# A transformer block on one core: scores on tiles of 32 rows, three steps moved off VectorE, and the high part of h rounded by GpSimd

## Chip, core and metric

One core of one Trainium2 chip runs the whole program. The metric is the device time of one execution in microseconds (us). Names of engines: PE is the matrix engine (PEld its weight loads), DVE is VectorE, ACT is ScalarE, POOL is GpSimd, SP is SyncE, which here only issues DMAs.

## What is computed

`x` is 128 sequences of 32 tokens of 128 features, `c` is one vector of 128 features for each sequence. 16 heads of 8 features, feed-forward width 512, all in 32-bit floats.

```python
ada = (c @ W_ada + b_ada)[:, None, :]
shift1, scale1, gate1, shift2, scale2, gate2 = split(ada, 6)
h = layernorm(x) * (1.0 + scale1) + shift1
Q, K, V = h @ Wq + bq, h @ Wk + bk, h @ Wv + bv         # (B, 32, 16, 8)
attn = softmax(einsum('bqhd,bkhd->bhqk', Q, K) / sqrt(8))
x = x + gate1 * (einsum('bhqk,bkhd->bqhd', attn, V) @ Wo + bo)
h = layernorm(x) * (1.0 + scale2) + shift2
return x + gate2 * (gelu(h @ W1 + b1) @ W2 + b2)
```

## The kernel before

**Tiling.** Four sequences of 32 tokens fill the 128 partitions. Four such groups make a tile of T = 512 columns, and NS = 8 tiles (t = 0 to 7) hold the input. `x_sb` holds all of `x`. Each tile passes two units: unit u = t prepares h for attention, unit u = t + 8 prepares h for the feed-forward part. Attention works on pairs n = 0 to 15, two for each tile.

**A unit.** DVE takes mean and variance (`group_stats`, `finish_stats`, whose last step `var` adds the epsilon). POOL computes `rstd` with a power (`rstd_of`), subtracts the mean and multiplies by `rstd` (`normalize`). PE transposes the result into a bank (`xn_transposes`). The scale is multiplied in by DVE (`scale_h`), or, for the units in `COPIED` (3, 4 and 5), ACT copies the bank (`copy_h`) and POOL multiplies. POOL adds the shift (`shift`), ACT rounds the high part to the reduced type of the matrix products (`high_of_h`), and POOL computes the low part as a difference (`low_of_h`). Products by `split_product` use both parts in three matmuls.

**Attention.** The keys are masked and spread by DMAs into `kexp`, where a block of rows holds only its own heads, so that a product over many rows gives the scores of single heads. `RT` = 2 row tiles of 64 rows with HR = 8 heads each; a call of `scores(n)` makes 2 x 4 x RT products into the two banks of `ps_s`. DVE takes the maximum over the keys and subtracts it (`max_of`, `less`), ACT takes the exponential (`exps`), PE transposes the probabilities in two parts of four (`prob_transposes`), ACT copies them out (`take_probT`), PE multiplies with the values (`values`), DVE normalizes (`normalize_heads`). Then the attention is transposed (`attn_transposes`), copied (`take_attnT`), multiplied by Wo (`out_project`), gated (`gate1`), transposed back (`branch_transposes`) and added to `x` (`add_attention`).

**Order.** Every engine runs a queue written out by hand, with semaphores between the queues and none within a queue to reorder it. `attend(t)` of each engine is one round of the attention loop; `feed(t)` is one round of the feed-forward part. In round t the scores of pairs 2t and 2t+1 are treated, unit t + 2 is prepared, and POOL normalizes unit t + 3. One 8-bank accumulation memory is shared: `ps_s` two banks, and `ps_p`, `ps_o`, `ps_x`, `ps_k`, `ps_q`, `ps_b` one bank each. `ps_b` serves the transposes of attention, the product by Wo and the branch in turn; `ps_x` serves the transposes of `xn` alone.

Two weight differences of the feed-forward part (`w1_lo`, `w2_lo`) are computed by POOL in round 6, and PE waits for them in round 7 (`up(0, 0)`).

Of the kernel before, what the change touches and what calls it, by code (L numbers as in the profile page):

```python
# [12 lines left out]
def dit_block(nc, x, cond, W_ada, b_ada, Wq, bq, Wk, bk, Wv, bv, Wo, bo, W1, b1, W2, b2, out):  # L13
# [18 lines left out]
    RT = 2  # L32
# [9 lines left out]
    with ExitStack() as ctx:  # L42
# [113 lines left out]
        def pair_heads(tile):  # L156
            return tile[:, :].rearrange("p (h k) -> p h k", k=N)
# [13 lines left out]
        COPIED = (3, 4, 5)  # L171
        K0_DVE = 3
# [16 lines left out]
        def _(sp):  # L189
# [25 lines left out]
            def expand_k(t):  # L215
                p = t % 2
                if t > 1:
                    sp.wait_ge(s_ps, 2 * t - 2)
                else:
                    sp.wait_ge(kexp_zero, 5)  # L220
# [39 lines left out]
        def _(pool):  # L260
# [19 lines left out]
            pool.memset(kexp[1][:, 4, :], 0.0).then_inc(kexp_zero, 1)  # L280
# [30 lines left out]
            def shift(u):  # L311
                h = per_batch(hT[u % 2][:, :])
                if u in COPIED:
                    pool.wait_ge(h_raw, u - 2)
                    pool.tensor_tensor(h, h, ada(SCALE1, u), ALU.mult).then_inc(h_scaled, 1)  # L315
# [3 lines left out]
            def low_of_h(u):  # L319
                pool.wait_ge(hhi_ready, u - 1)  # L320
# [20 lines left out]

            second_h()
# [52 lines left out]
        def _(pe):  # L395
            def xn_transposes(u):
                pe.wait_ge(xn_ready, u)
                if u > 1:
                    pe.wait_ge(h_scaled, u - 1)
                for j in range(SB):  # L400
                    c = slice(j * P, (j + 1) * P)
                    last = nc.tensor.transpose(ps_x[:, c], xn[u % 2][:, c], ident[:, :])  # L402
# [11 lines left out]
            def project_k(t):  # L414
                if t == 2:
                    pe.wait_ge(wlo_ready, 1)
                    pe.wait_ge(vx_ready, 2)
# [3 lines left out]
            def project_q(t):  # L421
                if t == 2:
                    pe.wait_ge(wlo_ready, 2)
                pe.wait_ge(vx_ready, t)
# [33 lines left out]
            def prob_transposes(n, j):  # L458
                pe.wait_ge(prob_ready, n + 1)
                if n or j:  # L460
                    pe.wait_ge(probT_ready, 2 * n + j)
                for g in range(HQ):
                    o = g // 2 * T + j * HR * N + g % 2 * P
# [3 lines left out]
            def values(n):  # L467
# [4 lines left out]
                if n:  # L472
                    pe.wait_ge(attn_ready, n)
                for j in range(2):
# [9 lines left out]
            def attn_transposes(t):  # L484
                pe.wait_ge(attn_ready, 2 * t + 2)
                if t:
                    pe.wait_ge(x2_ready, t)
                else:
                    pe.wait_ge(obias_ready, 1)
                for j in range(SB):  # L490
                    last = nc.tensor.transpose(ps_b[:, j * P:(j + 1) * P], attn[t % 2][:, j, :], ident[:, :])
                last.then_inc(attnT_ps, 1)

            def out_project(t):
                pe.wait_ge(attnT_ready, t + 1)
                nc.tensor.matmul(ps_b[:, :], wo_sb[:, :], attnT[:, :], start=True, stop=True).then_inc(wo_ps, 1)  # L496

            def branch_transposes(t):
                pe.wait_ge(z_ready, t + 1)
                for j in range(SB):  # L500
                    c = slice(j * P, (j + 1) * P)
                    last = nc.tensor.transpose(ps_b[:, c], zT[:, c], ident[:, :])
# [21 lines left out]
            def branch2_transposes(t):  # L524
# [32 lines left out]
            nc.tensor.transpose(ps_b[:, 0:P], cond_sb[:, :], ident[:, :]).then_inc(setupT_ready, 1)  # L557
# [8 lines left out]
            first_transposes(ps_x, 0)  # L566
# [17 lines left out]
            product(ps_b[:, 0:HALF], wq_sb, hT[0][:, SECOND], q0_ps)  # L584
            pe.wait_ge(wv_ready, 1)
            pe.wait_ge(biasT_ready, 2)
            product(ps_o[:, :], wv_sb, hT[0][:, :], v_ps)
            pe.wait_ge(h_ready, 1)
            pe.wait_ge(k0_act, 2)
            product(ps_k[:, :], wk_sb, hT[1][:, :], k_ps)  # L590
            scores(1)
            product(ps_q[:, :], wq_sb, hT[1][:, :], q_ps)
            pe.wait_ge(k_ready, 1)
            product(ps_k[:, :], wv_sb, hT[1][:, :], v_ps)
# [4 lines left out]
            pe.wait_ge(q_act, 1)  # L599
            for r in (GATE1, SHIFT2, SCALE2, GATE2):  # L600
                last = condition(r, ps_b[:, (r - GATE1) * B:(r - GATE1 + 1) * B])
# [3 lines left out]

            def out_bias():
                pe.wait_ge(wo_in, 16)
                pe.wait_ge(ada_ready, 2)
                nc.tensor.matmul(ps_b[:, 0:1], wo_sb[:, :], biasT[:, V_B:V_B + 1],
                                 start=True, stop=True).then_inc(obias_ps, 1)  # L610

            def attend(t):
# [6 lines left out]
                if t == 1:  # L619
                    project_k(2)  # L620
                    out_bias()
                if t + 1 < NS:
                    project_q(t + 1)
                else:
                    pe.wait_ge(ff_wlo_ready, 2)
                    pe.wait_ge(k_ready, NS - 1)
# [11 lines left out]
                if t + 1 == NS:  # L638
                    pe.wait_ge(vx_ready, NS)
# [10 lines left out]
            branch_transposes(NS - 2)  # L650
            pe.wait_ge(dif_ready, PAIRS)
            up(0, 2)
            prob_transposes(PAIRS - 1, 1)
# [36 lines left out]
            for i, bank in enumerate((ps_b, ps_x)):  # L690
# [11 lines left out]
        def _(act):  # L702
# [27 lines left out]
            def take_conditions():  # L730
                act.wait_ge(ada_ps, 2)
                act.wait_ge(scale2_ready, 1)
                for r in (GATE1, SHIFT2, SCALE2, GATE2):
                    bias = scale2_bias[:, :] if r == SCALE2 else biasT[:, ADA_B + r:ADA_B + r + 1]
                    last = nc.scalar.activation(adaT[:, r, :], ps_b[:, (r - GATE1) * B:(r - GATE1 + 1) * B],
# [3 lines left out]
            def copy_h(u):  # L739
# [5 lines left out]
                nc.scalar.activation(hT[u % 2][:, :], ps_x[:, :], ACT.Copy).then_inc(h_raw, 1)  # L745
# [21 lines left out]
            def take_attnT(t):  # L767
# [3 lines left out]
                nc.scalar.activation(attnT[:, :], ps_b[:, :], ACT.Copy).then_inc(attnT_ready, 1)  # L771

            def high_of_h(u):
                act.wait_ge(h_ready, u)
                if u >= NS + 2:
                    act.wait_ge(ff_ps, (u - NS - 2) * FC + FC)
                elif u > 3:
                    act.wait_ge(v_ps, u - 1)
# [15 lines left out]
            nc.scalar.activation(condT[:, :], ps_b[:, 0:P], ACT.Copy).then_inc(condT_ready, 1)  # L794
# [13 lines left out]
            clear_k(slice(5, 6))  # L808
# [8 lines left out]
            early_q(qT[0][:, SECOND], ps_b[:, 0:HALF])  # L817
# [368 lines left out]
```

## Time and profile before

| | |
|---|---|
| median of 3 runs | 160.56 us (160.42 to 162.34) |
| profiled execution | 160.12 us, of which the span of the profile is 158.2 us |
| ACT busy | 113.8 us (72%) in 186 instructions |
| POOL busy | 100.6 us (64%) in 104 instructions |
| granted clock of PE, mean over the span | 0.997 |
| DMA | 11.82 MB in 13542 packets |
| chain of work that ended last | PE 46%, POOL 21%, DVE 12%, issue 9%, ACT 7% |

The span runs from the first to the last instruction. A busy time counts the union of an engine's instructions; matmuls are pipelined, so that a row's duration reaches beyond the start of the next one, and the cost of a group of matmuls on PE's queue is read from start to start. The chain is followed back from the last instruction to whatever released it.

### The profile page before, as it was taken

The page shows a single profiled execution, that of the slowest core. Times are in us where ns is not written, and L with a number is a line of the kernel's source. Part 1 is how long each engine was busy: PE and PEld are TensorE (multiplying, and loading weights), DVE is VectorE, ACT ScalarE, POOL GpSimd, SP SyncE. Part 2 cuts the span into 40 slices and gives each one's busy share as a digit, 9 for nine tenths or more (in the row PEclk, how much of TensorE's full clock was granted, in tenths as well). Part 3 has the DMA queues.
Part 4 walks back from the last instruction along what each step waited for, and adds up shares of the span by engine and source line. Part 5 has one row for each costly group of instructions (what it writes and reads, how often), then busy time and mean ns, then how long its engine had stood idle before and what let it go on. Part 6 is the DMA issues. An engine that isn't in the chain of part 4 may idle for free.

```text
span 158.2 us, 5414 instructions
## 1 busy us (share of the span) xinstructions
PE 144.0 (91%) x2135; PEld 104.2 (66%) x2135; DVE 138.3 (87%) x316; ACT 113.8 (72%) x186; POOL 100.6 (64%) x104
## 2 busy tenths in 40 slices
PE   5967889798989899999999989799999999999992
PEld 5743366466757667676675746587788688878861
DVE  4997999689999899999999999899998996747863
ACT  1879766575695876757977358789597968688950
POOL 8689995573582690842907958979239798945100
PEclk9999999999999999999999999999999999999998
DMA  4950353263645465455445300000021020202213
GB/s 139 268 175 2 82 130 75 47 159 82 107 112 108 75 141 87 81 139 87 75 82 92 77 23 2 0 6 0 0 66 56 15 66 0 66 0 70 66 42 90
DMA packets 13542, 11.82 MB, mean 75 GB/s; under 512 B 1855, under 2 KB 11342, under 8 KB 13518
## 3 DMA queue, kind: packets, MB, share of 16 engines
q1 hardware_dynamic: 12158, 10.24, 29.5%
q10 hardware_dynamic: 1360, 1.25, 2.9%
q8 instruction: 17, 0.28, 0.8%
q14 instruction: 7, 0.06, 0.1%
HBM read 3.35 MB, written 2.10 MB: 34 GB/s over the span
## 4 chain that ended last, share of the span: by engine, by line
PE 46%; POOL 21%; DVE 12%; issue 9%; ACT 7%; DMA 2%; ACTq 2%; DVEq 0%
PE ps_p L464 6%; PE ps_s L454 6%; POOL hT L317 5%; PE ps_o L478 4%; POOL rstd L273 4%; POOL h_lo L321 3%; POOL xn L305 3%; DVE smax L920 3%; POOL xn L299 3%; PE ps_b L496 3%; ACT probT L765 2%; PE ps_k L412 2%; PE ps_p L518 2%; DMA x_sb<-in_x_dram 2%; PE ps_x L402 2%
## 5 line engine op out<-in xcount | busy, mean ns | idle before, releaser
L765 ACT ACTIVATE probT<-ps_p 128x512 f32<-128x512 f32 x32 | 19.1, 596 | 18.1 <-PE ps_p L464 18.1
L969 DVE TENSOR_TENSOR hid_lo<-hid,hid_hi 128x512 fp32r<-128x512 f32 x32 | 24.9, 782 | 7.7 <-ACT hid L791 7.6
L317 POOL TENSOR_TENSOR hT<-hT,adaT 128x512 f32<-128x512 f32 x15 | 17.4, 1159 | 20.8 <-DVE hT L904 20.6
L321 POOL TENSOR_TENSOR h_lo<-hT,h_hi 128x512 fp32r<-128x512 f32 x14 | 18.3, 1307 | 11.3 <-ACT h_hi L779 11.3
L464 PE MATMUL ps_p<-ident,prob 128*128 128x128 f32 x128 | 20.4, 282 | 2.9 <-ACT probT L765 2.9
L464 PEld LDWEIGHTS ps_p<-ident,prob 128*128 128x128 f32 x128 | 13.6, 140 | 12.4 <-issue 10.8
L920 DVE TENSOR_REDUCE smax<-ps_s 128x32 f32<-128x1024 f32 x16 | 19.5, 1218 | 2.3 <-PE ps_s L454 2.2
L454 PE MATMUL ps_s<-kexp,qT 64*32 64x256 f32 x512 | 18.1, 382 | 3.0 <-issue 1.2
L927 DVE TENSOR_TENSOR sdif<-ps_s,smax 128x1024 f32<-128x1024 f32 x16 | 19.6, 1222 | 0.5
L273 POOL TENSOR_TENSOR rstd<-var,minus_half 128x4 f32<-128x4 f32 (+1 forms) x17 | 18.1, 1062 | 0.8 <-DVE var L1003 0.4
L305 POOL TENSOR_TENSOR xn<-xn,rstd 128x512 f32<-128x512 f32 x15 | 17.0, 1135 | 1.1
L759 ACT ACTIVATE prob<-sdif 128x1024 f32<-128x1024 f32 x16 | 16.9, 1058 | 0.3 <-DVE sdif L927 0.3
L478 PEld LDWEIGHTS ps_o<-vexp,probT 128*32 128x32 f32 x1024 | 10.6, 109 | 8.9 <-issue 6.8
L299 POOL TENSOR_TENSOR xn<-x_sb,mv 128x512 f32<-128x512 f32 x15 | 16.3, 1087 | 0.0
L779 ACT ACTIVATE h_hi<-hT 128x512 fp32r<-128x512 f32 x14 | 8.9, 634 | 9.7 <-POOL hT L317 7.7
L884 DVE BATCH_NORM_STATS2 bn<-x_sb 128x6 f32<-128x128 f32 x64 | 14.0, 274 | 0.4 <-DMA x_sb<-in_x_dram 0.4
L454 PEld LDWEIGHTS ps_s<-kexp,qT 64*32 64x32 f32 x512 | 8.2, 106 | 7.0 <-issue 3.5
L478 PE MATMUL ps_o<-vexp,probT 128*32 128x36 f32 x1024 | 12.4, 199 | 0.0
L790 ACT ACTIVATE hid_hi<-ps_s,biasT 128x512 fp32r<-128x512 f32 x16 | 11.0, 689 | 0.9 <-PE ps_s L412 0.8
L791 ACT ACTIVATE hid<-ps_s,biasT 128x512 f32<-128x512 f32 x16 | 11.1, 692 | 0.0
L315 POOL TENSOR_TENSOR hT<-hT,adaT 128x512 f32<-128x512 f32 x3 | 3.2, 1053 | 9.8 <-ACT hT L745 9.8
L402 PE MATMUL ps_x<-ident,xn 128*128 128x128 f32 x60 | 9.0, 273 | 0.4 <-POOL xn L305 0.4
(170 smaller groups left out, 357.7 us busy)
## 6 DMA issues: line engine op xcount, KB each, us to landing
kexp<-kTm SPq DMA_DIRECT2D x49, 64.0 KB, 2.4
vexp<-vx SPq DMA_DIRECT2D x32, 72.0 KB, 2.4
x_sb<-in_x_dram SPq DMA_DIRECT2D x7, 256.0 KB, 4.3
out_dram<-x_sb SPq DMA_DIRECT2D x7, 256.0 KB, 2.3
w_sb<-in_L_cond_W_dram SPq DMA_DIRECT2D x2, 256.0 KB, 3.3
kexp<-kTm ACTq DMA_DIRECT2D x7, 64.0 KB, 2.6
x_sb<-in_x_dram SPq DMA_DIRECT2D x2, 128.0 KB, 2.8
wada_sb<-in_L_cond_W_ada_dram ACTq DMA_DIRECT2D x1, 256.0 KB, 4.4
```

The costliest lines, as they stand in the source:

```text
L273: pool.tensor_tensor(rstd[:, c], var[:, c], minus_half[:, 0:c.stop - c.start], ALU.pow).then_inc(rstd_ready, 1)
L299: pool.tensor_tensor(xn3, x3, along_features(mv[:, c, 0]), ALU.subtract).then_inc(xn_sub, 1)
L305: pool.tensor_tensor(xn3, xn3, along_features(rstd[:, c]), ALU.mult).then_inc(xn_ready, 1)
L317: pool.tensor_tensor(h, h, ada(SHIFT2 if u >= NS else SHIFT1, u % NS), ALU.add).then_inc(h_ready, 1)
L321: pool.tensor_tensor(h_lo[u % 2][:, :], hT[u % 2][:, :], h_hi[u % 2][:, :], ALU.subtract).then_inc(hlo_ready, 1)
L454: last = nc.tensor.matmul(ps_s[b * N:(b + 1) * N, o:o + HR * N], qT[p][rows, q], kexp[p][rows, :, q], start=True, stop=True)
L464: last = nc.tensor.transpose(ps_p[:, g * P:(g + 1) * P], prob[n % 2][:, o:o + P], ident[:, :])
L478: last = nc.tensor.matmul(ps_o[b * N:(b + 1) * N, o:o + Q4 * VW], probT[n % 2][:, j, g * P + b * N:g * P + (b + 1) * N], vexp[p][:, :, ((n ...
L765: nc.scalar.activation(probT[n % 2][:, j, :], ps_p[:, :], ACT.Copy).then_inc(probT_ready, 1)
L920: nc.vector.tensor_reduce(smax[n % 2][:, :], pair_heads(ps_s), axis=AX.X, op=ALU.max).then_inc(max_ready, 1)
L927: nc.vector.tensor_tensor(pair_heads(sdif[n % 2]), pair_heads(ps_s), smax[n % 2][:, :].unsqueeze(2).to_broadcast([P, 2 * H, N]), ALU.subtr ...
L969: nc.vector.tensor_tensor(hid_lo[:, c, :], hid[:, c, :], hid_hi[:, c, :], ALU.subtract).then_inc(hid_lo_ready, 1)
```

## The change

The row tiles become four of 32 rows, with HR = 4 heads each, so `scores(n)` makes 2 x 4 x 4 products of half the columns, and `ps_s` takes four banks, of which each is filled by half. The layout of `sdif` and `prob` keeps its size and is ordered by row tile. `kexp` shrinks to four slots, and fewer slots have to be cleared.

Four banks for the scores leave four others: `ps_p`, `ps_o`, `ps_k`, `ps_q`. The transposes of `xn` go to `ps_k` (`ps_q` for u = 3) in the attention rounds, those of the branch to `ps_o`, those of attention to `ps_k`, the product by Wo to `ps_p`; in the last rounds and in the feed-forward part two banks of the scores serve (`late_x`, `late_b`). PE gets the waits that this sharing needs.

Off DVE go: the multiply by the scale for units 6 to 9 (`COPIED` is now 3 to 9; ACT copies, POOL multiplies), the step `var` for the units from 5 on (POOL, ahead of `rstd`), and the two products for `kbias` (POOL). Of the first keys DVE places one head instead of three. POOL also rounds the high part of h for u below 10, in `low_of_h`, where ACT did it. The bias of the output product is computed ahead of the rounds, ACT takes the conditions before round 1, and `add_attention(t-2)` stands between `max_of(n)` and `less(n)`. `branch_transposes(6)` moves behind `up(0, 2)`.

```diff
-    RT = 2
+    RT = 4
-        ps_s = pb("ps_s", 2)
+        ps_s = pb("ps_s", RT)
         ps_p, ps_o = pb("ps_p"), pb("ps_o")
-        ps_x, ps_k, ps_q = pb("ps_x"), pb("ps_k"), pb("ps_q")
-        ps_b = pb("ps_b")
-        ps_ff = [ps_k[:, :], ps_q[:, :], ps_s[:, 0:T], ps_s[:, T:2 * T]]
+        ps_k, ps_q = pb("ps_k"), pb("ps_q")
+        s_banks = [ps_s[:, r * T:(r + 1) * T] for r in range(RT)]
+        ps_ff = [ps_q[:, :], ps_k[:, :], s_banks[0], s_banks[1]]
+        late_x, late_b = s_banks[2], s_banks[3]
...
-        COPIED = (3, 4, 5)
-        K0_DVE = 3
+        COPIED = range(3, NS + 2)
+        K0_DVE = 1
...
             def rstd_units(*units):
                 for u in units:
-                    rstd_of(groups_of(u % NS), u + 2)
+                    c = groups_of(u % NS)
+                    if u > 4:
+                        pool.wait_ge(mv_ready, u + 2)
+                        pool.wait_ge(var_ready, u + 1)
+                        pool.tensor_scalar(var[:, c], mv[:, c, 1], EPS, None, ALU.add).then_inc(var_ready, 1)
+                    rstd_of(c, u + 2)
...
             def low_of_h(u):
+                if u < NS + 2:
+                    pool.wait_ge(h_ready, u)
+                    if u > 3:
+                        pool.wait_ge(v_ps, min(u - 1, NS))
+                    pool.tensor_copy(h_hi[u % 2][:, :], hT[u % 2][:, :]).then_inc(hhi_ready, 1)
                 pool.wait_ge(hhi_ready, u - 1)
...
             def xn_transposes(u):
+                if u == 1:
+                    pe.wait_ge(k0_act, 2)
+                elif u == 2:
+                    pe.wait_ge(k_ready, 1)
+                elif u == 3:
+                    pe.wait_ge(ada_ready, 2)
+                elif u < NS + 2:
+                    pe.wait_ge(k_ready, min(u - 1, NS - 1))
+                    pe.wait_ge(attnT_ready, u - 3)
...
             def prob_transposes(n, j):
+                if n % 2 and j == 0 and n > 1:
+                    pe.wait_ge(z_ready, (n - 1) // 2)
                 for g in range(HQ):
-                    o = g // 2 * T + j * HR * N + g % 2 * P
+                    o = (2 * g + j) * HR * N
...
             def values(n):
+                if n % 2 and 1 < n < PAIRS - 1:
+                    pe.wait_ge(x2_ready, n // 2)
...
             def out_project(t):
                 pe.wait_ge(attnT_ready, t + 1)
-                nc.tensor.matmul(ps_b[:, :], wo_sb[:, :], attnT[:, :], start=True, stop=True).then_inc(wo_ps, 1)
+                if t < NS - 1:
+                    pe.wait_ge(probT_ready, 4 * t + 6)
+                nc.tensor.matmul(out_bank(t), wo_sb[:, :], attnT[:, :], start=True, stop=True).then_inc(wo_ps, 1)
...
             def branch_transposes(t):
                 pe.wait_ge(z_ready, t + 1)
+                if t < NS - 2:
+                    pe.wait_ge(attn_ready, 2 * t + 3)
...
             def attend(t):
                 n = 2 * t
                 take_probT(n - 1, 0)
-                if t == 1:
-                    take_conditions()
+                copy_h(t + 2)
                 take_probT(n - 1, 1)
-                if t + 2 in COPIED:
-                    copy_h(t + 2)
                 exps(n)
...
-                high_of_h(t + 2)
...
             def attend(t):
                 n = 2 * t
-                less_max(n)
+                max_of(n)
                 if t > 1:
                     add_attention(t - 2)
-                if t + 2 not in COPIED:
-                    scale_h(t + 2)
+                less(n)
```

## Rows read from the trace of the kernel before

**Rows 1.** The profile page, section 1: engine, busy us, share of span, instructions.
```profile
PE 144.0 (91%) x2135; PEld 104.2 (66%) x2135; DVE 138.3 (87%) x316; ACT 113.8 (72%) x186; POOL 100.6 (64%) x104
```

**Rows 2.** Busy times in stretches between the `smax` of even pairs: A:B length, busy (instructions).
```profile
24.75:38.45 13.70, 12.31 (x282) 8.52 (x269) 11.71 (x26) 9.05 (x17) 7.72 (x8) 1.00 0.40 90
38.45:48.75 10.30, 9.55 (x227) 6.57 (x228) 9.81 (x22) 7.38 (x12) 6.42 (x6) 1.00 0.57 111
48.75:59.32 10.57, 10.10 (x233) 7.00 (x232) 9.79 (x21) 7.69 (x12) 6.41 (x6) 1.00 0.56 106
69.46:79.59 10.13, 10.13 (x233) 6.98 (x233) 9.93 (x22) 7.81 (x13) 5.37 (x5) 1.00 0.49 84
```

**Rows 3.** The timeline of round 5: start us, duration us, engine, line, operation, tiles, count.
```profile
70.70 1.22 DVE L927 TENSOR_TENSOR sdif<-ps_s,smax 128x1024 f32<-128x1024 f32 x1
...
71.85 0.68 DVE L974 TENSOR_TENSOR x_sb<-ps_b,x_sb 128x512 f32<-128x512 f32 x1
71.96 1.06 ACT L759 ACTIVATE prob<-sdif 128x1024 f32<-128x1024 f32 x1
...
72.44 0.68 DVE L904 TENSOR_TENSOR hT<-ps_x,adaT 128x512 f32<-128x512 f32 x1
...
73.75 0.66 PE L464 MATMUL ps_p<-ident,prob 128*128 128x128 f32 x4
...
74.70 0.48 PE L409 MATMUL ps_q<-h_hi,wv_lo 128*128 128x512 f32 x1
...
75.55 0.63 PE L464 MATMUL ps_p<-ident,prob 128*128 128x128 f32 x4
...
75.93 0.49 PE L409 MATMUL ps_k<-h_hi,wk_lo 128*128 128x512 f32 x1
...
76.21 0.60 ACT L765 ACTIVATE probT<-ps_p 128x512 f32<-128x512 f32 x1 [0.32 <-PE ps_p L464]
...
76.73 1.02 PE L496 MATMUL ps_b<-attnT,wo_sb 128*128 128x512 f32 x2
...
77.68 0.77 PE L478 MATMUL ps_o<-vexp,probT 128*32 128x36 f32 x64
...
78.38 1.09 PE L454 MATMUL ps_s<-kexp,qT 64*32 64x256 f32 x32
...
79.40 0.66 PE L464 MATMUL ps_p<-ident,prob 128*128 128x128 f32 x4
79.59 1.22 DVE L920 TENSOR_REDUCE smax<-ps_s 128x32 f32<-128x1024 f32 x1
```

**Rows 4.** The timeline of round 1, with idle time before an instruction in brackets.
```profile
29.55 2.10 ACTq L184 DMA_DIRECT2D kexp<-kTm  x3
...
31.45 0.62 PE L454 MATMUL ps_s<-kexp,qT 64*32 64x256 f32 x2 [0.91 <-issue]
...
32.69 0.60 ACT L765 ACTIVATE probT<-ps_p 128x512 f32<-128x512 f32 x1
...
36.41 0.75 DVE L896 TENSOR_SCALAR var<-mv 128x4 f32<-128x4 f32 x1
```

**Rows 5.** The timeline of POOL before the rounds: its small and its one-input operations.
```profile
3.65 0.53 POOL L280 MEMSET kexp<- 128x512 f32 x1
...
12.89 0.29 POOL L325 CAST wq_hi<-wq_sb 128x128 fp32r<-128x128 f32 x1
...
18.60 0.22 POOL L353 TENSOR_SCALAR scale_bias<-biasT 128x1 f32<-128x1 f32 x1
```

**Rows 6.** The timeline of ACT and POOL in the feed-forward part.
```profile
137.32 1.49 POOL L317 TENSOR_TENSOR hT<-hT,adaT 128x512 f32<-128x512 f32 x1
138.85 0.63 ACT L779 ACTIVATE h_hi<-hT 128x512 fp32r<-128x512 f32 x1 [1.74 <-POOL hT L317]
```

**Rows 7.** The profile page, section 3: DMA queue, packets, MB, share of 16 engines.
```profile
q8 instruction: 17, 0.28, 0.8%
```

More of the change, by code:

```diff
@@ L340, in second_h @@
                 pool.tensor_tensor(h, h, add, ALU.add).then_inc(h0b_ready, 1)
+            pool.wait_ge(biasT_ready, 1)
+            pool.wait_ge(kmask_ready, 2)
+            pool.tensor_scalar(kbias[:, :], kmask[:, :], biasT[:, K_B:K_B + 1], None, ALU.mult).then_inc(kbias_ready, 1)
+            pool.tensor_scalar(kbias2[:, :], kmask2[:, :], biasT[:, K_B:K_B + 1], None, ALU.mult).then_inc(kbias_ready, 1)
             second_h()
@@ L416, in project_k @@
                     pe.wait_ge(wlo_ready, 1)
-                    pe.wait_ge(vx_ready, 2)
+                    pe.wait_ge(h_scaled, 2)
+                else:
+                    pe.wait_ge(attnT_ready, t - 2)
                 pe.wait_ge(k_ready, t - 1)
@@ L423, in project_q @@
                     pe.wait_ge(wlo_ready, 2)
+                    pe.wait_ge(h_raw, 1)
                 pe.wait_ge(vx_ready, t)
@@ L485, in attn_transposes @@
                 pe.wait_ge(attn_ready, 2 * t + 2)
-                if t:
+                if t < NS - 1:
+                    pe.wait_ge(k_ready, min(t + 2, NS - 1))
+                    pe.wait_ge(h_raw, t + 1)
+                else:
                     pe.wait_ge(x2_ready, t)
-                else:
-                    pe.wait_ge(obias_ready, 1)
                 for j in range(SB):
-                    last = nc.tensor.transpose(ps_b[:, j * P:(j + 1) * P], attn[t % 2][:, j, :], ident[:, :])
+                    last = nc.tensor.transpose(attn_bank(t)[:, j * P:(j + 1) * P], attn[t % 2][:, j, :], ident[:, :])
                 last.then_inc(attnT_ps, 1)
@@ L604, in _ @@
             values(0)
[L606 to L610, printed above, removed]
             def attend(t):
@@ L638, in attend @@
                 if t + 1 == NS:
-                    pe.wait_ge(vx_ready, NS)
+                    pe.wait_ge(attnT_ready, NS - 1)
                     up(0, 1)
@@ L744, in copy_h @@
                     act.wait_ge(hlo_ready, u - 3)
-                nc.scalar.activation(hT[u % 2][:, :], ps_x[:, :], ACT.Copy).then_inc(h_raw, 1)
+                nc.scalar.activation(hT[u % 2][:, :], x_bank(u), ACT.Copy).then_inc(h_raw, 1)
             def take_q(t):
@@ L829, in _ @@
             exps(1)
-            high_of_h(2)
+            take_conditions()
             def attend(t):
@@ L894, in finish_stats @@
                 last.then_inc(mv_ready, 1)
-                dve.wait_ge(mv_ready, u + 2)
-                nc.vector.tensor_scalar(var[:, c], mv[:, c, 1], EPS, None, ALU.add).then_inc(var_ready, 1)
+                if u < 5:
+                    dve.wait_ge(mv_ready, u + 2)
+                    nc.vector.tensor_scalar(var[:, c], mv[:, c, 1], EPS, None, ALU.add).then_inc(var_ready, 1)
             def scale_h(u):
@@ L1059, in _ @@
             v_blocks(0)
+            dve.wait_ge(biasT_ready, 2)
+            dve.wait_ge(obias_ps, 1)
+            nc.vector.tensor_tensor(obias[:, :], ps_q[:, 0:1], biasT[:, O_B:O_B + 1], ALU.add).then_inc(obias_ready, 1)
             less(0)
```

108 lines of the change are left out of this document (56 added, 52 removed).

## Prediction

> **What bounds the kernel now.** The profiled execution took 160.12 us: 158.2 us of span and 1.9 us around it. The median of the runs shown is 160.56 us, 0.3% above it. I sum against 160.12.
>
> I read the busy times first. PE and DVE are both busy about nine tenths of the span [rows 1], so neither can be dismissed as cover. Next I cut the span by rounds of the attention loop, from one `smax` of an even pair to the next. A round with u = t+2 in 6 to 9 takes 10.13 us, with PE busy for all of it and DVE for 9.93. A round with u = 4 or 5 takes 10.30 and 10.57, and the first takes 13.70 [rows 2]. Last I followed one round instruction by instruction [rows 3]. DVE goes from one start to the next without a gap, so in these rounds DVE ends last. PE trails by nothing: its `scores` end just as DVE comes for them. Two loops of almost equal length share the round, and taking work off DVE alone would leave the PE loop of about 10 us.
>
> **Scores on 32-row tiles.** Before, one call issues 32 PE instructions of 256 columns and the next group starts 1.02 us after it (78.38 to 79.40). After, it issues 64 instructions of 128 columns, on 16 tiles instead of 8. Bounds: if twice as many tiles stream half the columns, the call costs half, 0.51. If the issue of 64 instructions decides, the nearest row is `values`, also 64 instructions on narrow tiles: 0.70 (77.68 to 78.38), and 0.08 more for the longer stream of the last one, 0.78. I take 0.68, next to the `values` row, since the count of instructions is the same; a call saves 0.34 and at worst 0.24.
> The Trainium skill (TensorE: Matmul & The Clock Gate, section "Wait — 56ns, not 53.3ns?") says that starts of matmuls never come closer than about 25 ns, however few their columns. By that rule 64 of them would cost 1.6 us and the call would become 0.58 us slower; the 64 of `values` follow each other at 11 ns in this trace, so the rule does not hold here.
>
> **Steps off VectorE.** `scale_h` for u = 6 to 9 goes to ACT (copy) and POOL (multiply). It costs DVE 0.60 from start to start a round (as 71.85 to 72.44 for its neighbour). The `var` step costs DVE about 0.15 where it runs free. Where a POOL operation is in flight it took 0.75 (36.41) [rows 4]. Together DVE's round falls to about 9.3 us. The two `kbias` steps leave DVE in the prologue for an idle stretch of POOL; I cost them at nothing, since POOL stands waiting for `second_h` there (0.2 each, if that cover were gone). With HR = 4 ACT places 7 half-heads of `kexp` instead of 13 and clears fewer slots, which shortens ACT's queue but not the start: PE and DVE wait there for POOL's first `xn`.
>
> **High part of h on POOL.** No row shows a 128x512 cast on POOL. Below is the memset of the same size, 0.53; above is four times the 128-column cast, 4 x 0.29 = 1.16 [rows 5]. I take 0.7, because part of the 0.29 is fixed. `var` on POOL is priced by the small tensor_scalar, 0.22, and 0.3 with its wait. POOL's round: 5.37 busy as before [rows 2], plus 1.05 for the multiply (the rounds where it already stands show 6.42), 0.7 and 0.22, which makes 7.3 of a round under 10. Followed as a loop (transposes of `xn`, copy, multiply, shift, cast, low, var, rstd, the two of `xn`, and back to the transposes) I get 9.2 us, so it is covered by 0.7 us; if the cast costs 1.16 the cover is 0.2. On ACT the cast goes (0.6) and the copy comes (0.6), but ACT no longer waits for POOL's shift with `take_probT(n, 0)` queued behind. That wait is what made the rounds with u = 4, 5 slower than 10.13.
>
> **The new round.** Banks are now shared, and `add_attention` stands ahead of `less`, because `values(n-1)` waits for it. That puts 0.60 into the path max, add, less, exp, transposes. From `smax(n)`: 1.24 to add_attention, 0.60 to `sdif`, 1.26 to `prob` (70.70 to 71.96), 1.21 to the transposes (1.06 and 0.15), 0.95 over two groups of transposes to `project_v` (73.75 to 74.70), 0.80 for it (as 75.93 to 76.73 for `project_k`), 0.66 to the ACT copy (75.55 to 76.21), then 0.65 to `out_project`, which now waits for this copy since it writes `ps_p`. Then 0.95 and 0.70 (76.73, 77.68, 78.38), the new 0.68, and 0.19 to the next `smax` (79.40 to 79.59) [rows 3]. Sum 9.89 us. The other half's PE loop (two transposes and two copies, values, scores) ends at about 4.1 us from `smax(n)` and so before the transposes of `prob(n)` at 4.3: only one of the two faster `scores` of a round lies on the path. The other waits (`h_raw`, `k_ready`, `attnT_ready`, `z_ready`, `attn_ready`) are met 0.2 us or more ahead. The tightest is `xn_transposes` behind `mask_k`; behind it on PE stand the second transposes of prob.
>
> **The sum.** Rounds with u = 6 to 8: 3 x 0.25 = 0.75. Rounds u = 4, 5: 0.41 + 0.68 = 1.1. The half round to `smax(15)`: 0.15, since there the wait for POOL's `w1_lo` stays.
> The start up to the third even pair is the largest term. `take_probT(2, 0)` stands at 32.69, behind three DMA issues of ACT (2.10 us) that wait for DVE's `mask_k2`, and behind `high_of_h(3)` [rows 4]. With the conditions taken earlier and the cast gone I follow it to 31.75. From there: 0.75, 0.66, 0.65, 0.95, 0.70, 0.68, 0.19 give `smax(4)` at 36.3. It stood at 38.45, as PE did `project_v` first and DVE's blocked `var` delayed the gate. Gain 2.1.
> Together 4.1 us up to the last `smax`. Given back: in the feed-forward part POOL is the chain (ACT's `h_hi` waits 1.74 us for its shift) [rows 6], and two `var` steps now stand in it ahead of `rstd`: 2 x 0.33 = 0.66. Branch transposes behind `up(0, 2)`: 0.1. For PE's instruction fetch (below) I set aside 0.3. Net 3.0 us: 160.12 - 3.0 = 157.1, and 157.5 if taken from the median. I forecast 157.2 us.
>
> **Rivals.**
> (1) Scores do not get faster, because row tiles of one column group take turns. Against it: 8 tiles of two row groups already share 1.02 us. It would take back 0.34 nine times: 160.3 us.
> (2) The start gives little. PE's second `scores(3)` waited 0.91 for nothing that is shown, and the keys for `scores(4)` are issued no earlier than `mask_k2` allows; if that landing decides, half of 2.1 stays away, 158.3, and with all of it 159.3.
> (3) Slower than before: PE's code. PE's instruction queue moved 17 blocks of 16 KB [rows 7] for its 4270 instructions [rows 1]; the change adds 64 a pair, 1024 in all, thus 4 blocks, in the stretch with the most DMA. A late block cost 0.91 us at 31.45 [rows 4]. Three and a half such stalls on the path take the whole gain; from seven or eight the kernel is over 2% slower, 163.8. Against it: rounds with u = 6 to 8 lose nothing in fetch now. With four stalls, 160.8.
> (4) POOL becomes the bound: with the cast at 1.16 and every operation stretched as in the feed-forward part (a shift takes 1.49 there against 1.05), its loop reaches about 11.3 us and six rounds lose 1.4 each: 165.6. Against it: five operations in 5.37 us are unstretched [rows 2].
> (5) Instructions on narrow tiles start no closer than the 32 do now, 1.02 / 32 = 32 ns: a call of 64 costs 2.04, 1.36 over my 0.68, nine times, 169.4 us. The 64 of `values` in 0.70 speak against it. (At the Trainium skill's 25 ns the estimate would be 165.5.)
>
> **Chances.** Forecast 0.58 (its own range 155.5 to 158.6), (1) 0.12, (2) 0.13, (3) 0.10, (4) 0.05, (5) 0.02. The range 155.3 to 160.8 leaves out the bad ends of (3), (4), (5) and a start that gains more than I followed. Over 2% faster means under 157.35, about the least that a measurement here can tell from no change; it takes two thirds of the forecast's mass and a little of (2): 0.43. Within 2%: 0.46. Slower: 0.11.
>
> **What would show it.** After the change `scores` should read 64 instructions with 0.6 to 0.78 us to the next group; rounds should be 9.9 us; PE or the path through `sdif`, not DVE, should end last, with DVE waiting at `smax(n+1)` or at `smax(n+2)`; POOL's cast should read 0.6 to 0.8 and `h_lo` should no longer wait for ACT before u = 10; `smax(4)` should stand near 36.3. A `scores` of 1.0, a gap of PE marked as issue in more than two rounds, or a round over 10.1 would make the prediction wrong.

## The result and the profile after

The changed kernel takes 168.07 us (median of 4, 167.49 to 169.37); the kernel before ran beside it at 160.49 us. The ratio is 1.050, 95% interval [1.047, 1.053]: 5% slower, outside the range of 155.3 to 160.8. Some executions of a kernel are slower than its others: medians here are of all executions, ratios and the comparisons drawn from them of the fast ones alone. The profiled execution has a span of 166.6 us, 8.4 us more than before.

First the page: section 1, the instruction queue of section 3, and two groups of section 5 (busy us, mean ns of one | idle before, and what ended it).

```profile
PE 147.0 (88%) x2647; PEld 109.9 (66%) x2647; DVE 132.7 (80%) x297; ACT 107.7 (65%) x174; POOL 113.0 (68%) x128
...
q8 instruction: 21, 0.34, 0.8%
...
L967 DVE TENSOR_REDUCE smax<-ps_s 128x32 f32<-128x1024 f32 x16 | 19.6, 1224 | 10.4 <-PE ps_s L500 9.8
L500 PE MATMUL ps_s<-kexp,qT 32*32 32x128 f32 x1024 | 18.9, 278 | 6.7 <-issue 5.9
```

The same two groups on the page of before:

```profile
L920 DVE TENSOR_REDUCE smax<-ps_s 128x32 f32<-128x1024 f32 x16 | 19.5, 1218 | 2.3 <-PE ps_s L454 2.2
L454 PE MATMUL ps_s<-kexp,qT 64*32 64x256 f32 x512 | 18.1, 382 | 3.0 <-issue 1.2
```

DVE is 5.6 us less busy than in [rows 1], as intended, and now waits 10.4 us for scores instead of 2.3. `scores` has twice the instructions and is no less busy. Its idle time grew by 3.7 us, and the part of it marked as issue from 1.2 to 5.9: there PE waited for nothing that the profile shows. The instruction queue moved 21 blocks in place of 17 [rows 7].

Next the busy times between the `smax` of even pairs, and around `smax(15)` at 101.93 (columns as in [rows 2]; PEclk 1.00 throughout):

```profile
25.61:40.15 14.54, 11.86 (x360) 8.52 (x357) 10.94 (x22) 7.24 (x12) 8.29 (x8) 1.00 0.36 83
40.15:50.34 10.19, 10.11 (x296) 7.64 (x295) 9.32 (x20) 7.33 (x11) 7.34 (x8) 1.00 0.54 103
50.34:60.61 10.27, 10.19 (x296) 7.72 (x297) 9.31 (x20) 7.33 (x11) 7.30 (x8) 1.00 0.52 103
60.61:74.11 13.50, 10.93 (x296) 7.59 (x297) 9.53 (x20) 7.29 (x11) 7.27 (x8) 1.00 0.46 89
74.11:84.37 10.26, 10.18 (x296) 7.61 (x297) 9.48 (x20) 8.11 (x13) 7.30 (x8) 1.00 0.48 83
84.37:94.66 10.29, 9.48 (x292) 7.17 (x292) 9.47 (x19) 6.26 (x10) 7.77 (x9) 1.00 0.47 81
94.66:101.93 7.27, 4.91 (x149) 3.77 (x150) 4.23 (x8) 2.79 (x4) 5.37 (x6) 1.00 0.08 18
101.93:166.60 64.67, 59.21 (x409) 45.34 (x407) 51.06 (x104) 47.54 (x78) 39.80 (x37) 1.00 0.12 34
```

The last two stretches before:

```profile
89.73:94.84 5.11, 4.32 (x115) 2.98 (x113) 4.77 (x9) 2.54 (x4) 3.31 (x3) 1.00 0.15 33
...
94.84:158.20 63.36, 58.34 (x409) 45.44 (x408) 51.46 (x109) 48.08 (x79) 38.79 (x31) 0.99 0.12 34
```

Four rounds read 10.19 to 10.29, like those of before. One reads 13.50, with PE busy for 10.93 of it. So most of the loss is not spread over the calls: it is +0.9 up to `smax(2)`, +0.8 in the first round, +3.4 in one round, +2.2 in the half round to `smax(15)` and +1.3 behind it; the other four rounds together differ by 0.1. PE's rows of the timeline in the long round, and DVE's for the wait behind it:

```profile
63.59 0.77 PE L532 MATMUL ps_o<-vexp,probT 128*32 128x36 f32 x64
64.29 0.94 PE L500 MATMUL ps_s<-kexp,qT 32*32 32x128 f32 x49
66.64 0.45 PE L500 MATMUL ps_s<-kexp,qT 32*32 32x128 f32 x15 [1.41 <-issue]
67.01 0.66 PE L514 MATMUL ps_p<-ident,prob 128*128 128x128 f32 x4
...
67.18 1.22 DVE L967 TENSOR_REDUCE smax<-ps_s 128x32 f32<-128x1024 f32 x1 [1.96 <-PE ps_s L500]
...
71.06 0.77 PE L532 MATMUL ps_o<-vexp,probT 128*32 128x36 f32 x64
71.76 0.47 PE L500 MATMUL ps_s<-kexp,qT 32*32 32x128 f32 x25
73.22 0.85 PE L500 MATMUL ps_s<-kexp,qT 32*32 32x128 f32 x39 [0.98 <-issue]
```

A call of `scores` stops after 49 of its 64 instructions and goes on 1.68 us later, start to start; the next stops after 25 for 1.25 us. No semaphore is waited for inside a call. I counted the records of PE's queue, that is matmuls, weight loads and semaphore instructions (5472 here, 4427 in the kernel before): every such gap stands within three records behind number 193 + 256k, the edge of a 16 KB block of PE's code. Up to the last `smax` the changed kernel has seven gaps of 0.3 us or more at such edges, 8.9 us together, five of them inside `scores` and one right behind it; the kernel before has two, 2.0 us ([rows 4] shows the one at 31.45). (In these sums a gap that stands between two groups counts without the ordinary step from one to the other.) The three stretches that hold them lost 6.4 us (0.8, 3.4 and 2.2), for 6.9 us more of gaps.

An undisturbed call in another round (PE's rows) shows the gain that did not come:

```profile
58.80 0.77 PE L532 MATMUL ps_o<-vexp,probT 128*32 128x36 f32 x64
59.50 1.07 PE L500 MATMUL ps_s<-kexp,qT 32*32 32x128 f32 x64
60.50 0.44 PE L514 MATMUL ps_p<-ident,prob 128*128 128x128 f32 x2
```

The call costs 1.00 us (59.50 to 60.50; 0.99 to 1.09 over all undisturbed calls), as much as the 1.02 of [rows 3]. POOL did what was forecast:

```profile
54.72 0.61 POOL L349 CAST h_hi<-hT 128x512 fp32r<-128x512 f32 x1
55.41 1.29 POOL L351 TENSOR_TENSOR h_lo<-hT,h_hi 128x512 fp32r<-128x512 f32 x1
56.67 0.23 POOL L302 TENSOR_SCALAR var<-mv 128x4 f32<-128x4 f32 x1
```

### The profile page after: what moved, and what is told of

Its sections match the earlier page's. It is cut to its first block, busy times and chain, and to the rows that moved or that the text cites. A ratio compares the mean times of both kernels' runs of the same rounds, so it can differ in the third digit from the quotient of the medians.

```text
span 166.6 us, 6464 instructions
## 1 busy us (share of the span) xinstructions
PE 147.0 (88%) x2647; PEld 109.9 (66%) x2647; DVE 132.7 (80%) x297; ACT 107.7 (65%) x174; POOL 113.0 (68%) x128
## 3 DMA queue, kind: packets, MB, share of 16 engines
q10 hardware_dynamic: 1360, 1.25, 2.9%
## 4 chain that ended last, share of the span: by engine, by line
PE 58%; POOL 17%; issue 9%; DVE 5%; ACT 4%; ACTq 2%; DMA 1%; SPq 1%; POOLq 0%
PE ps_s L500 10%; PE ps_p L514 9%; PE ps_o L532 7%; PE ps_p L553 4%; POOL hT L342 4%; POOL h_lo L351 3%; POOL xn L329 3%; POOL xn L323 3%; PE ps_q L455 2%; PE ps_q L452 2%; PE ps_q L453 2%; POOL rstd L293 2%; ACTq L204 2%; PE ps_o L561 2%; DVE hid_lo L1016 2%
## 5 line engine op out<-in xcount | busy, mean ns | idle before, releaser
L1016 DVE TENSOR_TENSOR hid_lo<-hid,hid_hi 128x512 fp32r<-128x512 f32 x32 | 26.4, 834 | 7.7 <-ACT hid L843 7.7
L967 DVE TENSOR_REDUCE smax<-ps_s 128x32 f32<-128x1024 f32 x16 | 19.6, 1224 | 10.4 <-PE ps_s L500 9.8
L500 PE MATMUL ps_s<-kexp,qT 32*32 32x128 f32 x1024 | 18.9, 278 | 6.7 <-issue 5.9
L342 POOL TENSOR_TENSOR hT<-hT,adaT 128x512 f32<-128x512 f32 x15 | 17.4, 1160 | 8.4 <-DVE hT L951 7.9
L339 POOL TENSOR_TENSOR hT<-hT,adaT 128x512 f32<-128x512 f32 x7 | 7.4, 1052 | 23.1 <-ACT hT L800 23.1
L500 PEld LDWEIGHTS ps_s<-kexp,qT 32*32 32x32 f32 x1024 | 12.8, 103 | 10.3 <-issue 8.9
L293 POOL TENSOR_TENSOR rstd<-var,minus_half 128x4 f32<-128x4 f32 (+1 forms) x17 | 17.5, 1031 | 1.9 <-DVE var L1050 0.9
L329 POOL TENSOR_TENSOR xn<-xn,rstd 128x512 f32<-128x512 f32 x15 | 16.3, 1086 | 1.1
L778 ACT ACTIVATE kTm<-ps_k,kbias,kmask 128x512 f32<-128x512 f32 x12 | 8.6, 775 | 2.1 <-PE ps_k L595 2.1
L553 PE MATMUL ps_p<-attnT,wo_sb 128*128 128x512 f32 x14 | 7.7, 630 | 1.2 <-ACT probT L820 0.8
```

The source lines that it names most:

```text
L293: pool.tensor_tensor(rstd[:, c], var[:, c], minus_half[:, 0:c.stop - c.start], ALU.pow).then_inc(rstd_ready, 1)
L329: pool.tensor_tensor(xn3, xn3, along_features(rstd[:, c]), ALU.mult).then_inc(xn_ready, 1)
L342: pool.tensor_tensor(h, h, ada(SHIFT2 if u >= NS else SHIFT1, u % NS), ALU.add).then_inc(h_ready, 1)
L500: last = nc.tensor.matmul(ps_s[b * N:(b + 1) * N, o:o + HR * N], qT[p][rows, q], kexp[p][rows, :, q], start=True, stop=True)
L967: nc.vector.tensor_reduce(head_stat(smax[n % 2]), score_heads(), axis=AX.X, op=ALU.max).then_inc(max_ready, 1)
L1016: nc.vector.tensor_tensor(hid_lo[:, c, :], hid[:, c, :], hid_hi[:, c, :], ALU.subtract).then_inc(hid_lo_ready, 1)
```

## The experiments

Theory: PE reaches the edges of its code blocks before the next block can be used. Rivals: the steps on POOL or the shared banks make the loss; or each narrow instruction does.

**The count alone, on the kernel before.**

```diff
+ for c in range(2):   # column halves of the same 64-row tile
+     matmul(ps_s[b*N:(b+1)*N, oc:oc + HR*N//2], qT[p][rows, q], kexp[p][rows, hc, q])
```

> The kernel before, with each matmul of scores cut into two column halves of 128 on the same 64-row tile: 64 instructions a call instead of 32, nothing else changed. Fetch theory: 1024 more PE instructions make four more code blocks, and gaps of PE marked as issue appear in four to six places; with 64 instructions at 16.7 ns or more a call takes 1.02 to 1.1 us: 164.5 us (163 to 167.5). Rival (the count alone costs nothing, it was the rest of the change): 160.5 to 161.5 us, with no more gaps than before.

170.65 us, ratio 1.064 [1.057, 1.070]. Windows and timeline of this run:

```profile
39.57:52.01 12.44, 11.14 (x296) 8.73 (x296) 9.52 (x21) 7.80 (x12) 6.40 (x6) 1.00 0.47 90
...
62.98:75.98 13.00, 11.30 (x297) 8.63 (x298) 10.27 (x21) 7.36 (x11) 5.36 (x5) 1.00 0.46 90
```

```profile
42.87 0.66 PE L456 MATMUL ps_s<-kexp,qT 64*32 64x128 f32 x17
44.83 1.32 PE L456 MATMUL ps_s<-kexp,qT 64*32 64x128 f32 x47 [1.30 <-issue]
46.08 0.65 PE L466 MATMUL ps_p<-ident,prob 128*128 128x128 f32 x4
```

Nothing else was changed, and eight gaps of 8.5 us together appear, again at edges 193 + 256k. That is 6.5 us more of gaps, where the span grew by 9.7. The time is above my range too, since I missed the price of a call: it now takes 1.38 to 1.42 us, not 1.02 to 1.1.

**The count taken back, on the changed kernel.**

```diff
-    RT = 4
+    RT = 2      # scores in two of the four banks
```

The keys go back to eight slots with it, with their clearing, and DVE places three heads of the first keys again; the shared banks, the steps off DVE and the cast stay.

> The changed kernel with only the scores put back on 64-row tiles in two banks (32 instructions of 256 columns a call); the shared banks, the steps off VectorE and the cast on POOL all stay. Fetch theory: the PE gaps marked as issue fall back to one or two, the calls of scores stay at 1.02 us, undisturbed rounds read 10.2 us: 160.5 us (159.3 to 161.8). Rival (the slowdown comes from the steps moved to POOL or from the order that the shared banks force): it stays above 164 us, with rounds over 11 us and gaps at the same places.

163.89 us, ratio 1.020 [1.015, 1.026]: 4.2 us faster than the changed kernel, but above my range. Two rounds, and the stretch from `smax(4)` to `smax(15)`:

```profile
41.35:51.59 10.24, 10.16 (x233) 7.02 (x233) 9.27 (x20) 7.34 (x11) 7.34 (x8) 1.00 0.53 102
51.59:61.83 10.24, 10.16 (x232) 7.15 (x232) 9.28 (x20) 7.34 (x11) 7.31 (x8) 1.00 0.59 108
...
41.35:98.00 56.65, 55.17 (x1269) 38.62 (x1269) 51.08 (x103) 39.17 (x59) 41.65 (x45) 1.00 0.49 91
```

That stretch takes 56.7 us, against 61.8 in the changed kernel and 56.4 in the kernel before. No gap is left at an edge (the longest step at one, 0.39 us, is as long in other rounds away from edges), and the queue moved 17 blocks. Behind `smax(15)` it is as slow as the changed kernel (64.4 us, where the kernel before took 63.4), and so is the start: `smax(0)` stands at 16.83 in place of 14.38. PE's transposes into `ps_k` waited there for ACT, which with eight slots places 13 half-heads of keys, the last 8 out of that bank, where four slots need 7 and 4. During that wait PE's granted clock fell to 0.50, the lower of its two levels (1.2 GHz), and it stayed there until 20.8. This makes the run a fair test of the rounds, but not of the start:

```profile
15.07 0.72 PEld L446 LDWEIGHTS ps_k<-ident,xn 128*128 128x128 f32 x4 [2.87 <-issue]
15.10 1.09 PE L446 MATMUL ps_k<-ident,xn 128*128 128x128 f32 x4 [2.42 <-ACT kexp L770]
```

```profile
14.00:20.80 6.80, 5.70 (x12) 3.02 (x12) 3.84 (x7) 2.37 (x5) 4.23 (x6) 0.50 0.01 3
```

**The edges moved: instructions added in PE's prologue.** The first on the changed kernel, the second on the kernel before.

```diff
+ for _ in range(40):   # 160 PE instructions
+     nc.tensor.matmul(ps_q[:, 0:1], ident[:, :], ident[:, 0:1])
```

> The changed kernel, with 40 matmuls of one column added in TensorE's idle prologue (160 PE instructions with their weight loads), which compute nothing that is used. They take no time that matters (about 1 us where PE waits for inputs), but every later PE instruction moves by 160 against the edges of the 256-instruction blocks in which PE's code comes. Fetch theory (the changed kernel's six gaps of 1.2 to 1.7 us stand at block edges that PE reaches too early): the edges move, the gaps change place, and from the times at which PE passed each instruction the shortfalls sum to 6.7 us in place of 9.4: 165.5 us (164.3 to 166.8). Rival (the gaps belong to waits of certain rounds, or each instruction has a price of its own): the gaps stay at the same lines and rounds and the time is 168.1 +- 0.5.

```diff
+ for _ in range(44):   # 176 PE instructions
+     nc.tensor.matmul(ps_q[0:32, 0:1], ident[0:32, 0:32], ident[0:32, 0:1])
```

> The kernel before, with 44 matmuls of 32 rows and one column in TensorE's idle prologue (176 PE instructions, about 2 us in which PE waits for inputs anyway), so that the block edges of PE's code fall elsewhere. Fetch theory: the two gaps of before (1.3 and 0.7 us) go, one of about 0.7 us appears near instruction 3089 of the old count; 159.7 us (158.9 to 160.9). Rival (the two gaps are other waits, or the padding is not free): both gaps stay at the same groups and the time is 160.4 us or up to 2 us above it.

Neither padding was hidden, so both times missed. The first took 185.42 us (1.156 [1.149, 1.164]): its 80 one-column matmuls on the full 128x128 array, each with its weight load, were busy for 17.1 us, 0.21 each. The second took 163.87 us (1.019 [1.017, 1.022]): its 88 on one 32x32 tile took 4.8 us, 0.055 each, and `smax(0)` came 4.4 us later. From `smax(0)` on they can still be compared. The first takes 152.2 us from there, like the changed kernel's 152.2; its gaps stand again at instructions 193 + 256k, which are now other points of the program (PE's rows of the timeline):

```profile
60.60 0.37 PE L500 MATMUL ps_s<-kexp,qT 32*32 32x128 f32 x2 [1.54 <-issue]
...
67.67 0.49 PE L500 MATMUL ps_s<-kexp,qT 32*32 32x128 f32 x26 [1.18 <-issue]
...
72.77 0.48 PE L500 MATMUL ps_s<-kexp,qT 32*32 32x128 f32 x28 [0.78 <-issue]
```

Now rounds 2 and 5 are long (13.64 and 13.10), and round 4, the long one of the changed kernel, reads 10.26. So a gap belongs to the place in the code and not to a wait of a round. The gaps of 0.3 us or more sum to 7.2 us, and the stretch is no shorter for it: a microsecond of gaps is not a microsecond of time. The first round, from `smax(2)` to `smax(4)`, shows it: 13.35 us without a gap, where the changed kernel took 14.54 with 2.8 us of them. In the padded kernel before, both gaps are gone, as expected, the one expected in their place is not there, and the stretch from `smax(0)` took 143.1 us in place of 143.9: two gaps of 2.0 us cost 0.8. (Up to `smax(4)` it gained 1.1, 23.0 us in place of 24.1 from `smax(0)`.)

**Neighbours in one column strip.**

```diff
-    for b in range(Q4):
-        for r in range(RT):
+    for r in range(RT):
+        for b in range(Q4):
```

> The changed kernel with the loops of scores turned (row tiles outside, the four column strips inside), so that neighbours never share a column strip. Theory that instructions of one column strip take turns: the 16.7 ns from start to start fall to about 10, a call takes 0.7 to 0.8 us instead of 1.0 to 1.09, rounds without a gap come to 9.9 us, but PE reaches block edges sooner, so the gaps stay or grow: 166.5 us (165 to 168.5). Rival (each narrow instruction costs 16.7 ns whatever its neighbours): calls stay at 1.0 to 1.09 us and the time at 168.1 us.

171.57 us, ratio 1.065 [1.057, 1.073]. Undisturbed calls take 0.99 to 1.09 us (one 1.20), as in the changed kernel: the theory that one strip's instructions take turns falls. The span grew by 2.6 us over the changed kernel's. The gaps, 10.2 us in sum, are 1.3 of it. Most of the rest follows the gap of 1.87 us in the first round, at whose end PE's granted clock fell to 0.50 for 3.4 us:

```profile
32.80:36.20 3.40, 3.38 (x14) 2.80 (x15) 2.45 (x2) 1.20 (x2) 2.38 (x3) 0.50 0.69 172
```

From the end of that gap to `smax(4)`, the next gap (1.20 us in both) left out, it took 7.8 us, and 6.3 in the changed kernel, where the clock stayed at 1.00 after a gap of 1.61. So a gap may cost a second time, by the clock; but after the gap of 2.0 us in this run, which ended at 98.70, the clock stayed at 1.00, and what makes it fall stays open.

**Half the columns.**

```diff
+    hn = HR if n == 0 else HR // 2
-    kexp[p][rows, :, q]
+    kexp[p][rows, 0:hn, q]
```

> The changed kernel, but from the second pair on each scores instruction streams 64 columns instead of 128: half of the scores are left out (the old ones stay in the banks). Asks what sets the 12.5 to 14 ns from start to start in a call of 64 instructions. If it is a price of each instruction on 32-row tiles, the last of 64 still starts 0.80 to 0.89 us after the first, the next group at 1.0 minus the 0.05 to 0.1 of the shorter last stream, and the time stays at 167.5 us. If it is the streaming of columns, the last starts at 0.6 us or earlier, near the 0.58 of values with its 36 columns; the gaps at block edges grow by what the calls save and the time stays within 166 to 168.5 us.

165.63 us in one run. Calls outside gaps take 0.77 to 0.96 us, the last instruction starting 0.63 to 0.82 after the first. A call (PE's rows) and two rounds:

```profile
57.92 0.85 PE L501 MATMUL ps_s<-kexp,qT 32*32 32x64 f32 x64
58.70 0.66 PE L515 MATMUL ps_p<-ident,prob 128*128 128x128 f32 x4
```

```profile
39.14:49.04 9.90, 9.83 (x296) 7.50 (x295) 9.23 (x19) 7.33 (x11) 7.33 (x8) 1.00 0.55 102
49.04:59.02 9.98, 9.91 (x298) 7.61 (x299) 9.19 (x21) 7.38 (x11) 7.28 (x8) 1.00 0.56 110
```

Neither answer was whole. Start to start, an instruction of 64 columns costs 10 to 13 ns and one of 128 columns 12.5 to 14, so that half the stream saves much less than half: each instruction has a price of its own. With these shorter calls the rounds take 9.9 us. That is what I had summed for them, but with a call of 0.68, which none of these reaches.

**Narrow instructions kept apart**, on the changed kernel.

```diff
-    project_q(t + 1); values(n - 1); scores(n + 1)
+    values(n - 1); project_q(t + 1); scores(n + 1)
```

The second half of the round likewise with `project_k`, and `up` where it stands in their place.

> The changed kernel with one product of PE moved between values and scores in both halves of a round (project_q or up after values, project_k or up after values), so that the 256 narrow instructions no longer run back to back. Same instructions, other order. PE now waits for ACT's second probT copy ahead of values, about 0.7 us twice a round, which costs up to 8 us over six rounds. Theory (a gap is what the run of PE instructions ahead of a block edge falls short of the time that the fetch of the next block needs): 0.65 to 0.8 us more lie in each run-up, so the gaps fall from 1.2 to 1.7 us each to 0.9 or less and their sum from 8.9 us to under 5: 171 us (168 to 174). Rival (gaps have a size of their own at an edge inside scores): they stay at 1.2 to 1.7 us.

175.44 us in one run, since rounds without a large gap now take 12.0 us: the waits for `probT` cost more than I thought. At the two edges of the long round (PE's rows):

```profile
69.96 0.45 PE L500 MATMUL ps_s<-kexp,qT 32*32 32x128 f32 x15 [0.82 <-issue]
...
76.92 0.85 PE L500 MATMUL ps_s<-kexp,qT 32*32 32x128 f32 x39 [0.48 <-issue]
```

The same instructions at the same edges, with one product more in the run-up: 1.68 and 1.25 us became 1.09 and 0.75, and all gaps together 5.7 us in place of 8.9. So their size depends on how fast PE ran up to the edge. The fall is less than I expected (0.9 us or less each, under 5 in sum), and not all fell: one reads 1.66 us from start to start, where it was 1.74.

**The steps alone, on the kernel before**, in four parts: (a) all of them, (b) with `var` of the last four units back on DVE, (c) with `var` on DVE for all units, (d) the cast of h and the earlier conditions only. The first keys, the bias of the output product and the places of `add_attention` and `branch_transposes(6)` stay as before in all four.

```diff
+ COPIED = range(3, NS + 2)          # a, b, c
+ POOL_VAR = range(5, UNITS)         # a; b: range(5, UNITS - 4); c, d: none
+ pool.tensor_copy(h_hi, hT)         # all four, units below 10
```

> The kernel before, with only the second half of the change: the three steps off VectorE, the high part of h by POOL in the attention rounds and the conditions taken earlier on ACT; banks and scores as before. Theory (the code blocks of the extra scores instructions made the change slow, not these steps): no new gaps of PE; rounds stay at PE's 10.15, those with u = 4 and 5 come down to it (0.5 us), the start up to the third even pair gains up to 1.2 us, the feed-forward part gives back 0.9 us for var on POOL: 160.0 us (159.0 to 161.3). Rival (the steps themselves make rounds or the feed-forward part longer): 162 us or more.

> As the run with the steps alone, but var goes back to VectorE for the last four units, whose rstd stands in the chain of the feed-forward part. Theory (var on POOL lengthens that chain by about 0.7 us twice over, half of it hidden): 0.7 us faster than the run with all steps, 159.3 us (158.4 to 160.5). Rival (the chain has that much slack, or VectorE's own delay for var is as long): no difference between the two, within 0.3 us.

> As the run with the steps alone on the kernel before, but var stays on VectorE for all units; scale_h and the high part of h are still on ACT and POOL. Asks whether var on POOL pays in the attention rounds. Theory (rounds are bound by PE at 10.1 us, VectorE has the 0.2 us to spare, and a var that waits on POOL's port only delays POOL otherwise): within 0.4 us of the run with var on POOL in the attention rounds only, 157.9 us (157.2 to 158.6). Rival (VectorE, blocked for 0.75 us where a var meets a POOL operation, still sets rounds): 0.75 us or more slower than that run, 158.7 to 160 us.

> The kernel before with the high part of h cast by POOL in the attention rounds and the conditions taken earlier on ACT, and nothing else: scale_h, var and kbias stay on VectorE, banks and scores as before. Theory (the gain of the steps comes from ACT no longer standing on POOL's shift in front of take_probT in the start and in the rounds with u = 4 and 5): most of the gain, 158.3 us (157.6 to 159.2). Rival (it comes from VectorE's lighter load): 160.0 to 160.8 us.

(a) 159.61 us, 0.990 [0.987, 0.993]. (b) 157.93 us, 0.982 [0.978, 0.987]. (c) 158.51 us, 0.981 [0.975, 0.987]. (d) 159.95 us, 0.993 [0.990, 0.996]. So the steps are not the cause: kernels with them are 1 to 2% faster, and `var` on POOL behind the rounds takes back about 1.3 us by the ratios (a against b), while in the rounds it is worth nothing that can be measured (b against c). The rival came within 0.1 us on (d), the theory missed by 1.6: less than half of the gain of (c) came with the cast and the conditions. But neither (c) nor (d) has a gap at an edge, and from `smax(0)` on (c) takes 142.0 us, (d) 143.4, and the kernel before with its gaps moved away 143.1. So 0.8 us of the gain of (c), and all of that of (d), may be the gaps' going and not the steps' own worth. Windows and timeline of (c):

```profile
25.13:37.73 12.60, 11.55 (x297) 8.25 (x290) 11.35 (x24) 7.71 (x13) 8.72 (x9) 1.00 0.38 89
...
48.47:58.40 9.93, 9.93 (x233) 7.02 (x231) 9.73 (x21) 7.23 (x12) 7.04 (x7) 1.00 0.56 109
```

```profile
89.03 1.22 DVE L931 TENSOR_REDUCE smax<-ps_s 128x32 f32<-128x1024 f32 x1
...
93.12 1.22 DVE L931 TENSOR_REDUCE smax<-ps_s 128x32 f32<-128x1024 f32 x1
```

Its span is 156.5, 1.7 us less than before: 0.7 up to `smax(4)` (37.73 in place of 38.45), nothing over the five rounds to `smax(14)` (51.3 in both), and 1.0 in the half round to `smax(15)` (4.09 in place of 5.11), where the wait of PE's weight load for POOL's `w1_lo` fell from 1.0 to 0.2; what of the steps made POOL earlier there was not separated. All of the 0.7 may be the going of the first gap, as the padding alone gained 1.1 there. All four beat both kernels, (b) and (c) by the most.

**`var` of the last four units, on the changed kernel.**

```diff
- if u > 4:
+ if 4 < u < UNITS - 4:     # on POOL; the others on DVE
```

> The changed kernel with one thing undone: var of the last four units is back on VectorE. On the kernel before this was worth 1.7 us (159.6 against 157.9). If the feed-forward chain through POOL is the same in both kernels: 166.4 us (165.7 to 167.1), with the stretch from the last smax to the end at 63.4 us in place of 64.7. Rival (the chain has slack in the changed kernel): 168.1 us, unchanged.

166.92 us, ratio 1.034 [1.028, 1.041], against 1.050. The stretch from `smax(15)` is as expected (the profiled execution took 171.0 us, with gaps of up to 2.1 us and 3.4 us of the lower clock ahead of this stretch):

```profile
105.81:169.20 63.39, 58.73 (x409) 45.37 (x407) 49.88 (x108) 47.77 (x78) 37.61 (x33) 1.00 0.12 34
```

## Why the prediction was wrong

**PE's fetch, rival (3), was the main cause, and was mis-sized.** The prediction counted blocks: four more, four stalls of 0.91. Sizing the fetch term by that count was the first failed step. What decides is how soon PE reaches the edge after the fetch of the next block has started. `values` and `scores` are now 128 PE instructions each, side by side, together as many as a block in 1.8 us, and where an edge fell well inside that run PE stood for 1.2 to 1.7 us. The stretches with gaps lost 6.4 of the 8.4 us; the allowance was 0.3. With the scores back on 64-row tiles the gaps were gone and `smax(4)` to `smax(15)` took 56.7 in place of 61.8. The 0.91 was too small as well, because it was read in brackets behind the modelled end; from start to start that gap is 1.3.

**The scores call, the 0.68 us.** This is the second failed step. The call took 0.99 to 1.09 us. Rival (1), with a chance of 0.12, had the size right (no faster) and not the reason: with neighbours in different strips the calls stayed at 0.99 to 1.09. Taking `values` as the nearest row "since the count of instructions is the same" was the error: its 36 columns are not 128, and 0.08 for the longer last stream did not cover the other 63. The bound of 0.78 was no bound: even with 64 columns the calls took 0.77 to 0.96.

**The round of 9.89 us.** The chain fits, the term in it was off: with 1.02 for 0.68 it gives 10.2, and the rounds measured 10.19 to 10.29. With short calls they took 9.90 and 9.98, a little less than the chain gives for calls of 0.77 to 0.96 (9.98 to 10.17). Rounds with u = 4 and 5 gained 0.4 together (20.46 against 20.87), not 1.1; those with u = 7 and 8, which had no large gap, lost 0.13 and 0.15 instead of gaining 0.25.

**The start, the gain of 2.1.** `smax(4)` stood at 40.15 and not at 36.3. Two gaps (1.61 and 1.20) lie in that round. But even without gaps, with the steps alone, it came to 37.7: 0.7 gained, a third of what I followed, and the gap's going alone can make that. With everything in place and no gap in the round, from `smax(0)` to `smax(4)` took 24.0 us (the padded changed kernel) against 24.1 in the kernel before and 23.0 in its padded form: no run shows a gain of the change there.

**Given back behind the rounds, 0.66.** It was 1.3. The two `var` steps in POOL's chain took 0.66 and 0.67 us each, where I had 0.33 from rows of POOL in calm stretches; putting them back restored 63.4 us.

**Right:** the cast at 0.61 (0.7 forecast), POOL's round at 7.3, `h_lo` no longer waiting for ACT, and no round bound by POOL. The first 0.9 us, up to `smax(2)`, I did not settle; other kernels with and without the change show 24.8 to 25.7 there.

## What to carry to other kernels

Splitting matmuls into more and narrower ones cost twice here: each has a price of its own, and they use up code faster. Before splitting, count PE's instructions, weight loads and semaphore instructions included, and look for long runs of short ones: 256 in 1.8 us outran the fetch at seven edges here, the 192 in 1.7 us of the kernel before at two. In the trace, look for gaps marked as issue inside an unbroken call. Then change one thing at a time: here a gain of 1 to 2% from the light steps was hidden under a loss of 5 to 6% from the tiles, their banks and the reordering that came with them (1.050 against 0.990, 1.034 against 0.982).

## What the runs showed of the hardware

Worked out from the trace's records of the instruction queue: for some of the edges, PE's last start ahead of it less the landing of the next block, and the gap that followed.

```
after:   -0.34 1.68 | -0.21 1.61 | 0.13 1.25 | 0.20 1.20 | 1.03 0.33 | 1.46 0.00
before:   0.10 1.29 |  0.82 0.68 | 1.20 0.03
split:   -0.15 1.74 |  0.22 1.11 | 0.79 0.50 | 1.31 0.11
apart:    0.36 1.09 |  0.70 0.70 | 1.13 0.17
```

Each pair is margin and gap in us; "split" is the count alone, "apart" the narrow instructions kept apart. The changed kernel's two other edges with a gap (1.74 and 1.20 us from start to start) have margins of -0.17 and 0.31. At these edges, wherever a gap over 0.1 is left, the two add up to 1.3 to 1.6 us, and at all such edges of these kernels and of the run with the loops turned to 1.2 to 1.7: by these figures a block could be used only about 1.4 us after it landed. In the rounds each block (0.9 to 1.6 us on the queue) was fetched while PE ran the one ahead of it. The changed kernel's fetches started 44 to 195 records into that block: 0.7 to 1.2 us before PE reached the edge where a gap over 1 us followed, 2.5 us or more before it where none did. What starts a fetch stays open: for the gap at 71.96 it started at 70.91, though PE had been in the block ahead since 66.64. The Trainium skill (Runtime: NRT & Kernel Launch, section "Instruction fetch mechanics") says that code comes in 16 KiB blocks of 256 instructions, the next one while the current one runs, and that crossing an edge is mostly hidden. The traces agree on the 256 and on the order; hidden it is in the kernel before at all but two edges, and not in the changed one.

Tiles gave less than their number: 32 instructions of 256 columns on 8 tiles took 1.02 us, 64 of 128 on 8 tiles 1.40, 64 of 128 on 16 tiles 1.00 to 1.09. The Trainium skill (TensorE: Matmul & The Clock Gate, section "Measured speedup vs the span model") gives a pack of tiles the length of one matmul and about 4 ns for each further tile. Here one costs 12.5 ns or more at 128 columns with a weight load for each, so that rule does not carry over to this call.
